# Shifted copies of 127 partitions, issued as 112 and 15 partitions

### What does this kernel compute?

```python
x = x + L0(x)        # gates, moving averages over the tokens, layer norm
x = x + L1(x)        # one 512 x 512 matrix, picked per sequence, and a bias
# L2: a five-point stencil over tokens and features, edges reflected
yp_x = jnp.pad(y, ((0, 0), (0, 0), (1, 1)), mode='reflect')
lap_x = (yp_x[:, :, :-2] - 2.0 * y + yp_x[:, :, 2:]) / (dx * dx)
yp_y = jnp.pad(y, ((0, 0), (1, 1), (0, 0)), mode='reflect')
lap_y = (yp_y[:, :-2, :] - 2.0 * y + yp_y[:, 2:, :]) / (dy * dy)
du_dt = zX[:, :, None] * lap_x + zY[:, :, None] * lap_y + zR[:, :, None] * y * (1.0 - y)
x = x + du_dt
x = x + L3(x)        # three MLPs 512 -> 2048 -> 512, mixed by a gate that reads token 0
```

### What does the change do?

Each of the four copies of 127 partitions is issued as two, of 112 and 15 partitions. The single reflected edge rows are issued ahead of them, as before. VectorE waits for the larger count. The same bytes are moved to the same places.

```diff
+SPANS = ((0, 112), (112, P - 1))
...
             sp.dma_start(shift[0:1, 0, c], x[0:1, 1, c]).then_inc(shift_loaded[h][0], 16)
             sp.dma_start(shift[P - 1:P, K - 1, c], x[P - 1:P, K - 2, c]).then_inc(shift_loaded[h][1], 16)
             sp.wait_ge(x2_done, X2_AT[h, 0])
-            sp.dma_start(shift[0:P - 1, K - 1, c], x[1:P, 0, c]).then_inc(shift_loaded[h][1], 16)
+            for a, b in SPANS:
+                sp.dma_start(shift[a:b, K - 1, c], x[a + 1:b + 1, 0, c]).then_inc(shift_loaded[h][1], 16)
             sp.wait_ge(x2_done, X2_AT[h, K - 1])
-            sp.dma_start(shift[1:P, 0, c], x[0:P - 1, K - 1, c]).then_inc(shift_loaded[h][0], 16)
+            for a, b in SPANS:
+                sp.dma_start(shift[a + 1:b + 1, 0, c], x[a:b, K - 1, c]).then_inc(shift_loaded[h][0], 16)
...
             if i == OUTER:
                 for h in range(1 + p):
                     for n in range(2):
-                        dve.wait_ge(shift_loaded[h][n], 32)
+                        dve.wait_ge(shift_loaded[h][n], 16 * (1 + len(SPANS)))
```

### What does the profiler show before the change?

How to read it: one execution, slowest core, us unless ns; L and a number is a source line. 1 busy time by engine, 2 the same in 40 slices (tenths; PEclk the granted TensorE clock), 3 DMA queues, 4 the chain that set the end, 5 groups by cost and what they waited for, 6 DMA issues and landing times.

```text
span 463.3 us, 5084 instructions; the slowest of 8 cores (458.1 to 463.3 us)
## 1 busy us (share of the span) xinstructions
PE 414.6 (89%) x2038; PEld 350.6 (76%) x2038; DVE 309.3 (67%) x432; ACT 150.6 (33%) x212; POOL 100.7 (22%) x70
## 2 busy tenths in 40 slices
PE   5966999875579908999999999999999999999997
PEld 5745788775479908888888888888888888888886
DVE  3999829999576926874646364576464634873847
ACT  2454362241555621331313051404040523140400
POOL 1624527777234680000000000000000000110000
PEclk9897899977889967999999999999999999999999
DMA  7990202000400000252222222252222222162002
GB/s 130 290 330 9 90 3 91 1 1 10 173 1 1 8 23 17 91 183 91 92 91 93 91 91 92 91 181 92 91 92 91 92 91 92 59 213 92 0 1 91
DMA packets 8799, 40.03 MB, mean 86 GB/s; under 512 B 1226, under 2 KB 2118, under 8 KB 4680
## 3 DMA queue, kind: packets, MB, share of 16 engines
q1 hardware_dynamic: 7448, 30.27, 19.4%
q0 software_dynamic: 1328, 9.44, 5.8%
HBM read 38.13 MB, written 1.05 MB: 85 GB/s over the span
## 4 chain that ended last, share of the span: by engine, by line
PE 69%; DVE 17%; DMA 6%; ACT 3%; SPq 2%; issue 1%; POOL 1%; DVEq 0%; ACTq 0%
PE psum L152 21%; PE psum L153 21%; PE psum L154 21%; DMA temporal<-x 4%; PE psum L1563 3%; DVE x_prefix L1043 3%; DVE trace L1043 2%; DMA raw<-in_wg 2%; DVE last_state L1047 1%; DVE x_prefix L1029 1%; DVE trace L1029 1%; DVE trace L1053 1%; SPq L430 1%; DVE soma L875 1%; POOL w_lo L707 1%
## 5 line engine op out<-in xcount | busy, mean ns | idle before, releaser
L152 PE MATMUL psum<-a_hi,w_hi 128*128 128x512 f32 (+4 forms) x572 | 214.8, 376 | 39.5 <-DVE a_lo L1154 13.4
L153 PE MATMUL psum<-a_lo,w_hi 128*128 128x512 f32 (+4 forms) x572 | 211.9, 370 | 0.0
L154 PE MATMUL psum<-a_hi,w_lo 128*128 128x512 f32 (+4 forms) x572 | 211.3, 369 | 0.0
L152 PEld LDWEIGHTS psum<-a_hi,w_hi 128*128 128x128 f32 x572 | 113.0, 198 | 59.4 <-POOL w_lo L707 13.0
L154 PEld LDWEIGHTS psum<-a_hi,w_lo 128*128 128x128 f32 x572 | 112.7, 197 | 17.7
L153 PEld LDWEIGHTS psum<-a_lo,w_hi 128*128 128x128 f32 x572 | 113.1, 198 | 17.1
L1183 DVE SCALAR_TENSOR_TENSOR a_lo<-psum,a_hi 128x512 fp32r<-128x512 f32 x48 | 32.8, 689 | 79.9 <-ACT a_hi L686 79.9
L686 ACT ACTIVATE a_hi<-psum 128x512 fp32r<-128x512 f32 x48 | 28.3, 597 | 145.0 <-PE psum L154 144.8
L482 ACT ACTIVATE w_hi<-raw 128x2048 fp32r<-128x2048 f32 x27 | 51.6, 1909 | 14.7 <-DMA raw<-in_swi 6.4
L1188 DVE TENSOR_TENSOR w_lo<-raw,w_hi 128x2048 fp32r<-128x2048 f32 x21 | 47.9, 2281 | 0.0
L724 POOL DMA_INDIRECT raw<-in_wi,row_at x4 | 3.8, 948 | 179.1 <-DVE x_prefix L1197 179.1
(11 more groups left out here) (198 smaller groups left out, 381.4 us busy)
## 6 DMA issues: line engine op xcount, KB each, us to landing
raw<-in_swi SPq DMA_DIRECT2D x8, 1024.0 KB, 4.8
raw<-in_swo SPq DMA_DIRECT2D x8, 1024.0 KB, 4.8
raw<-in_g SPq DMA_DIRECT2D x3, 1024.0 KB, 4.8
x_prefix<-in_xp SPq DMA_DIRECT2D x4, 256.0 KB, 8.8
raw<-in_wg SPq DMA_DIRECT2D x4, 256.0 KB, 8.6
raw<-in_wg SPq DMA_DIRECT2D x1, 1024.0 KB, 13.2
x<-in_xo SPq DMA_DIRECT2D x1, 1024.0 KB, 15.0
trace<-in_xt SPq DMA_DIRECT2D x1, 1024.0 KB, 13.9
```

The costliest lines, as they stand in the source:

```text
L152: pe.matmul(out, w_hi, x_hi, start=start, stop=False)
L153: pe.matmul(out, w_hi, x_lo, start=False, stop=False)
L154: return pe.matmul(out, w_lo, x_hi, start=False, stop=stop)
```

### How fast was the old version?

| | before |
|---|---|
| time, median of 3 runs | 465.59 us (465.26 to 473.81) |
| profiled execution: its time | 465.5 us |
| profiled execution: span, slowest core (core 2) | 463.3 us |
| PE busy | 414.6 us (89%) |
| DVE busy | 309.3 us (67%) |
| ACT busy | 150.6 us (33%) |
| POOL busy | 100.7 us (22%) |
| chain that ended last: PE, DVE, DMA | 69%, 17%, 6% |
| in the chain: DMA temporal<-x | 4% |
| DVE temporal<-temporal,x (L1131), x2 | 4.3 us busy, mean 2167 ns, 11.8 us idle before |

### Did it help?

Change in run time: +2.3%.

| | before | changed |
|---|---|---|
| time of the executions | 465.26, 465.59, 473.81, 475.19 us | 475.83, 476.54, 476.57, 479.07 us |
| median | 469.7 us | 476.56 us |
| ratio | | 1.0231 (95%: 1.0187 to 1.0275) |
| profiled execution: span, slowest core | 463.3 us (core 2) | 474.0 us (core 1) |

A forecast was written before the change was run, and what follows sets the result against it. The prediction took the shifted copies to set the pace where the change acts, and TensorE in the rest. The next product starting near 182 instead of 189, 7 us less, should reach the end: 458.6 us, range 453 to 463.

The forecast's parts named there:

- The copies land in about 3 us instead of 11 to 16.: Shifted copies: 127 rows look like one DMA engine alone; 112 rows divide over 16 engines, landing in about 3 us.
- GpSimd and VectorE exclude each other: Before the first MLP product: VectorE's remaining 8 us and GpSimd's 10 us run one after the other, ending near 181.
- The next product starts 7 us earlier: Product after the first MLP product: needs both VectorE and GpSimd, so starts near 182 instead of 189, 7 us less.
- The rest of the run is TensorE's, so time won here should reach the end.: After the changed stretch: TensorE sets the pace, so the 7 us won should reach the end.
- The way to a slower kernel: First MLP product: new 3 to 5 us gaps drop the clock, copies crawl, 467 us; slower by over 2%: 0.01.

### Why was the prediction wrong?

The main cause of the slowdown is TensorE's granted clock on one pair of cores or more. In the profiled execution cores 0 and 1 are granted 0.81 for some 160 us right behind the stencil, and end at 473.5 and 474.0 us. The cores that keep 1.00 end at 451.8 to 456.7 us. A pair that ends at 470 us or later appeared in 13 of 14 executions of the changed kernel, and in 4 of 46 of the kernel before; since the slowest core is timed, the kernel takes 476.56 us. Whether the pair appears hangs on how TensorE does the first MLP product, now in pieces with short stops: with the same fast copies and the product held back until it could run in one go, the time was 465.39 us.

Point by point:

- *The copies land in about 3 us instead of 11 to 16.* Right: 2.2 us for 112 partitions and 2.4 us for 15 against 16.24 us for the last copy before, and VectorE no longer waits for them. The Trainium skill, page "DMA: Bandwidth & Descriptors", section "Why a DMA increments its semaphore by 16 and not by 1", puts a copy of 127 partitions on one engine, as 127 has no larger divisor up to 16, and so 112 on 16 and 15 on 15. The fall in the time to landing agrees with that, though no row here shows the single engines.
- *GpSimd and VectorE exclude each other, so that much of the won time is given back.* Right: a VectorE instruction that started 0.70 us after GpSimd's w_lo took 4.83 us and ended 0.56 us after it. The Trainium skill, page "SBUF — State Buffer", section "SBUF: two separate sides", calls the port pair of the two an exclusive lock, held for the whole instruction, also between a VectorE instruction with two inputs from SBUF and a GpSimd instruction that reads SBUF. The trace agrees: the same VectorE instruction took 1.50 us for the chunk pair before, and 4.83 us here.
- *The next product starts 7 us earlier, as it needs what VectorE and GpSimd do one after the other.* Right in size, and in part by luck: the stretch from the end of L1 to the next product went from 27.4 to 21.2 us, 6.3 us less. The forecast had the two engines done at 181 us, 19 us after the end of L1; they were done after 17 us (on core 1 at 177.03 against 160.08). But the next product then waited for TensorE itself, which had the last 24 matmuls still to do, 4.5 us from 176.74 to 181.23, most of it at half clock; the forecast had left 1 us for that.
- *"The rest of the run is TensorE's, so time won here should reach the end."* This step failed. It took for granted that TensorE would run the rest at the clock it had before. Four cores of the profiled execution do: their median is 454.1 us, where that of the eight cores before was 461.3 us, and the one execution of 14 with no slowed pair took 459.51 us, against 464.99 us for the kernel before beside it. On the slowed pair the rest is done at 0.81: 631 matmuls in 158 us, where a core at 1.00 did 715. That is 18.6 us lost against 7 us won at the median core.
- *The way to a slower kernel was half clock behind the new gaps, with copies that stay slow: 467 us, and a chance of 0.01 for slower by over 2%.* The copies were fast. The half clock was there (until 180.5 us on core 0), but costs only about 2 us: with the three short gaps filled and the last one left the kernel took 458.5 us, with the last filled and the others left 456.5 us. The times before held a hint that I had passed over: one execution of three took 473.81 us. Which cores were slow in it is not known.

What brings the slowed pair is narrowed down, not settled. It is not the split copies by themselves: with them in place and TensorE's first MLP product merely held back until GpSimd was done, the kernel took 465.39 us, with a slowed pair in 1 of 10 executions. It is not the amount of work of TensorE: the kernel before with its pause of 12.84 us filled by 132 idle matmuls took 464.79 us, the same as the 464.71 us beside it, and the changed kernel with all its gaps filled took 456.93 us, with no slowed pair in 4 executions. It is not a short pause alone: the kernel before with only 4.4 us of its pause left took 465.51 us. What the kernels with a frequent slowed pair have in common is a first product done in pieces: 7 to 11 us of work with short stops, then a further stop. In the changed kernel the stops are 1.2, 0.4, 1.2 and 4.5 us; when only the first half's copies were split they are 1.2, 0.4 and 9.5 us, and three of four executions took 479 to 480 us. Fill the last stop or the three others, and the pair was gone in all 8 executions. Three reservations stand. The filled kernels ran on two chips, and the unaltered changed kernel in sessions of its own, so a share of the chip isn't excluded, though the changed kernel had slowed pairs in each of its three sessions. (The product held back ran on the same chip as the changed kernel, and there it was 1 of 10 executions against 6 of 6.) Each filled form ran only four times. And why such a pattern acts on two cores together was not tried.

### What carries over to other kernels?

A copy of 127 partitions is worth splitting (16 us to 2.4 us here), but when eight cores run TensorE without a break, removing a wait changes its pattern of stops, and the granted clock of the next 160 us can hang on that. So look at every core's span and clock, not at the slowest core's chain, and count in how many executions a pair of cores falls behind. Where a stage leaves TensorE short gaps, filling them with matmuls that nobody reads is a cheap try: with 57 of them the kernel took 457 us, on another chip than the 476 us without them, and 1.9% less than the kernel before beside it; 36 in the last gap alone did as much.

### What did the hardware show that was not expected?

- The granted clock has a third value, 0.81, between its two levels of 1.2 and 2.4 GHz. It began near 51.6 or 184.6 us in the changed kernel's first profile and ended some 160 us later each time, the later one under unbroken TensorE work. It lets TensorE do 631 matmuls in 158 us instead of 715, so about seven in the time of eight. The Trainium skill, page "TensorE: Matmul & The Clock Gate", Part 1, section "Seeing it yourself", tells of such a third clock of 13/16 under a peak-current limit, and has it take a whole die. The value agrees (13/16 = 0.81). The extent doesn't: here cores 2 and 3 stood at 1.00 while cores 0 and 1 of their die were at 0.81, all four with TensorE at work, and 40 of 46 executions of the kernel before have no core with a mean clock under 0.92; the measurement decides.
- The stretch behind the stencil began between 183.9 and 184.9 us on all eight slowed cores of three profiles, though they had come out of their last stop anywhere between 174.8 and 176.9 us, and had had the full clock back for 4 to 6 us. In these profiles the two cores of a slowed pair left that stop within 1.8 us of each other, and other pairs mostly 2.0 us or more apart; but one pair 1.2 us apart was not slowed. In the profile of the one execution of the changed kernel that escaped, all four pairs left that stop 3.2 us or more apart. With the three short gaps filled, pairs 0.2 and 1.0 us apart were not slowed. Each core's times count from its own start, so this is a hint and no more.
